# Chunk 3 of each expert's second product as three rounded passes, its halves made by VectorE

**Trace summary.** How to read it: one execution, slowest core, us unless ns; L and a number is a source line. 1 busy time by engine, 2 the same in 40 slices (tenths; PEclk the granted TensorE clock), 3 DMA queues, 4 the chain that set the end, 5 groups by cost and what they waited for, 6 DMA issues and landing times.

```text
span 235.9 us, 3295 instructions; the slowest of 8 cores (232.1 to 235.9 us)
## 1 busy us (share of the span) xinstructions
PE 220.2 (93%) x1221; PEld 138.0 (58%) x1221; DVE 110.7 (47%) x278; ACT 132.6 (56%) x201; POOL 45.8 (19%) x49
## 2 busy tenths in 40 slices
PE   8679998979999899999999999999988899999993
PEld 8455874746565555755666556455448766653342
DVE  1977717254283651541632524522037677666112
ACT  4615557577867568579677685675520160054650
POOL 7150220222224122322232224224020000000000
PEclk9965999999999999999999999999999999999999
DMA  4796065020208202113422031010000000000000
GB/s 118 136 336 251 6 264 225 0 67 26 89 0 269 89 0 89 38 54 103 168 89 89 4 89 56 35 47 0 0 0 0 3 0 0 0 3 0 1 3 24
DMA packets 7205, 16.33 MB, mean 69 GB/s; under 512 B 899, under 2 KB 1924, under 8 KB 6676
## 3 DMA queue, kind: packets, MB, share of 16 engines
q1 hardware_dynamic: 6724, 15.50, 19.4%
q10 hardware_dynamic: 464, 0.61, 1.4%
HBM read 15.95 MB, written 0.16 MB: 68 GB/s over the span
## 4 chain that ended last, share of the span: by engine, by line
PE 82%; DVE 8%; DMA 4%; issue 2%; ACT 1%; SPq 1%; ACTq 0%
PE ps L970 24%; PE ps L955 6%; PE ps L957 6%; PE ps L956 6%; DMA wt_cls<-in_wt_cls 4%; PE ps L1064 4%; PE ps L1206 3%; PE ps L1243 3%; PE ps L1254 2%; PE ps L1036 2%; PE ps L1078 2%; PE ps L1037 2%; DVE mx L840 2%; PE ps L1061 2%; PE ps L1018 1%
## 5 line engine op out<-in xcount | busy, mean ns | idle before, releaser
L970 PE MATMUL ps<-hid_f,w_f 128*128 128x512 f32 x128 | 67.3, 611 | 2.5 <-issue 2.3
L440 ACT ACTIVATE hid_f<-ps,cols 128x512 f32<-128x512 f32 x64 | 42.5, 677 | 30.4 <-PE ps L957 30.2
L955 PE MATMUL ps<-xh_t,w_l 128*128 128x512 f32 x64 | 44.4, 694 | 0.0
L366 POOL TENSOR_TENSOR w_l<-w_f,w_h 128x512 fp32r<-128x512 f32 x16 | 21.4, 1337 | 72.5 <-ACT w_h L391 72.5
L429 ACT ACT_TABLE_LOAD x26 | 33.4, 1283 | 0.5
L384 POOL TENSOR_TENSOR acc<-acc,prod 128x512 f32<-128x512 f32 x14 | 17.7, 1268 | 54.0 <-DVE prod L647 54.0
L739 DVE STREAM_TRANSPOSE turned<-ps 128x192 f32<-128x192 f32 (+1 forms) x12 | 4.3, 361 | 48.0 <-PE ps L1078 48.0
L970 PEld LDWEIGHTS ps<-hid_f,w_f 128*128 128x128 f32 x128 | 21.4, 189 | 9.1 <-issue 6.2
L957 PE MATMUL ps<-xl_t,w_h 128*128 128x512 f32 x64 | 25.7, 402 | 0.0
L956 PE MATMUL ps<-xh_t,w_h 128*128 128x512 f32 x64 | 25.6, 400 | 0.0
L955 PEld LDWEIGHTS ps<-xh_t,w_l 128*128 128x128 f32 x64 | 12.4, 194 | 13.2 <-issue 12.2
(11 more groups left out here) (226 smaller groups left out, 315.2 us busy)
## 6 DMA issues: line engine op xcount, KB each, us to landing
w_f<-in_w SPq DMA_DIRECT2D x32, 256.0 KB, 2.9
gate_b<-gates_scratch SPq DMA_DIRECT2D x4, 1024.0 KB, 6.0
cb<-in_c_b SPq DMA_DIRECT2D x1, 960.0 KB, 11.7
wts<-in_wts SPq DMA_DIRECT2D x1, 672.0 KB
turns<-in_c_rope SPq DMA_DIRECT2D x1, 512.0 KB, 11.9
x_in<-in_x SPq DMA_DIRECT2D x1, 256.0 KB, 4.4
wt_loc<-in_wt_loc ACTq DMA_DIRECT2D x1, 256.0 KB, 6.0
wt_cls<-in_wt_cls SPq DMA_DIRECT2D x1, 256.0 KB, 10.6
```

The lines of the kernel that those rows point to most:

```text
L366: g.tensor_tensor(w1_l[:, e % 2, :], w1_f[:, e % WBUF, :], w1_h[:, e % 2, :].bitcast(F32), ALU.subtract).then_inc(w1_ready, 1)
L440: ins = nc.scalar.activation(hid_f[:, u % RING, :], bank(H_BANK + u % 2), ACT.Gelu, bias=b1[:, u:u + 1])
L955: mm(dst, w1_l[:, s % 2, fs], xh_t[:, :], start=True, stop=False)
L970: mm(bank(Y_BANK), w2_f[:, s % WBUF, f * P:(f + 1) * P], hid_f[:, u % RING, :], start=f == 0, stop=f == FC - 1).then_inc(chunk_done, 1)
```

**Old kernel.**

| what | value |
|---|---|
| median of 3 runs | 237.57 us |
| the profiled execution | 237.68 us |
| its span, slowest core | 235.9 us |
| spans of the 8 cores | 232.1 to 235.9 us |
| TensorE matmul busy | 220.2 us, 93% |
| VectorE busy | 110.7 us, 47% |
| ScalarE busy | 132.6 us, 56% |
| GpSimd busy | 45.8 us, 19% |
| chain that ended last: TensorE / VectorE / DMA | 82% / 8% / 4% |
| granted TensorE clock, slowest core | 0.977 |

**Task.**

```python
xn = _layernorm(x, axis=-1)
x = x + _L0_attn_ref(xn, ...) + _L0_ffn_ref(xn, ...)     # attention and experts
xn = _layernorm(x, axis=-1)
x = x + _L1_attn_ref(xn, ...) + _L1_ffn_ref(xn, ...)

# _L0_ffn_ref
logits = -dist2 + jnp.einsum('bld,ed->ble', x, rw) + rb
topv, topi = jax.lax.top_k(logits, TOP_K)
w = jax.nn.softmax(topv, axis=-1)
hidden = jax.nn.gelu(jnp.einsum('bld,efd->blef', x, w1) + b1, approximate=False)
exp_out = jnp.einsum('blef,edf->bled', hidden, w2) + b2
sel = jnp.take_along_axis(exp_out, topi[..., None], axis=2)
fused = jnp.sum(w[..., None] * sel, axis=2)
```

**Change tried.** For chunk 3 of every expert's second product the fp32 product becomes three passes of rounded type (low weights by high hidden, high by high, high by low). VectorE makes the halves: at the start of group s, behind the gating of expert s-2, it rounds chunk 3 of the second weights of expert s-1 and of the hidden layer, and subtracts for the low halves. The halves of the weights have two buffers, those of the hidden layer three slots. Chunks 0 to 2 stay as they were.

```diff
+SPLIT_EARLY = (3,)
+SPLIT_LATE = ()
+SPLIT_CHUNKS = tuple(sorted(SPLIT_EARLY + SPLIT_LATE))
+NSP = len(SPLIT_CHUNKS)
+HSLOTS = 3
...
-        hid_h = sb("hid_h", [P, FC, S], F32R)
-        hid_l = sb("hid_l", [P, FC, S], F32R)
+        w2_h, w2_l = (sb(n, [P, 2, NSP * P], F32R) for n in ("w2_h", "w2_l"))
+        hid_h, hid_l = (sb(n, [P, HSLOTS, S], F32R) for n in ("hid_h", "hid_l"))
...
+            def split_w2(s):
+
+                dve.wait_ge(w2_arrived[s % WBUF], 16 * (s // WBUF + 1))
+                if s >= 2:
+                    dve.wait_ge(chunk_done, (s - 1) * FC)
+                for k, f in enumerate(SPLIT_CHUNKS):
+                    ins = v.tensor_copy(w2_h[:, s % 2, k * P:(k + 1) * P], w2_f[:, s % WBUF, f * P:(f + 1) * P])
+                ins.then_inc(w2_high, 1)
+                dve.wait_ge(w2_high, s + 1)
+                for k, f in enumerate(SPLIT_CHUNKS):
+                    ins = v.tensor_tensor(w2_l[:, s % 2, k * P:(k + 1) * P], w2_f[:, s % WBUF, f * P:(f + 1) * P],
+                                          w2_h[:, s % 2, k * P:(k + 1) * P].bitcast(F32), ALU.subtract)
+                ins.then_inc(w2_ready, 1)
+
+            def split_hidden(s, f):
+
+                u, at = s * FC + f, half_slot(s, f)
+                dve.wait_ge(gelu_done, u + 1)
+                if s * NSP + SPLIT_CHUNKS.index(f) >= HSLOTS:
+                    back = s * NSP + SPLIT_CHUNKS.index(f) - HSLOTS
+                    dve.wait_ge(chunk_done, back // NSP * FC + SPLIT_CHUNKS[back % NSP] + 1)
+                v.tensor_copy(hid_h[:, at, :], hid_f[:, u % RING, :]).then_inc(hid_high, 1)
+                dve.wait_ge(hid_high, split_count(s, f))
+                v.tensor_tensor(hid_l[:, at, :], hid_f[:, u % RING, :], hid_h[:, at, :].bitcast(F32), ALU.subtract
+                                ).then_inc(hid_low, 1)
...
                 if s >= 2:
                     gated(s - 2)
+                if s:
+                    split_w2(s - 1)
+                    for f in SPLIT_EARLY:
+                        split_hidden(s - 1, f)
...
             gated(E - 2)
+            split_w2(E - 1)
+            for f in SPLIT_EARLY:
+                split_hidden(E - 1, f)
...
-                pe.wait_ge(gelu_done, u + 1)
-                mm(bank(Y_BANK), w2_f[:, s % WBUF, f * P:(f + 1) * P], hid_f[:, u % RING, :], start=f == 0, stop=f == FC - 1
-                   ).then_inc(chunk_done, 1)
+                if f in SPLIT_CHUNKS:
+                    pe.wait_ge(w2_ready, s + 1)
+                    pe.wait_ge(hid_low, split_count(s, f))
+                    k, at = SPLIT_CHUNKS.index(f), half_slot(s, f)
+                    high, low = (w[:, s % 2, k * P:(k + 1) * P] for w in (w2_h, w2_l))
+                    mm(bank(Y_BANK), low, hid_h[:, at, :], start=f == 0, stop=False)
+                    mm(bank(Y_BANK), high, hid_h[:, at, :], start=False, stop=False)
+                    mm(bank(Y_BANK), high, hid_l[:, at, :], start=False, stop=f == FC - 1).then_inc(chunk_done, 1)
+                else:
+                    pe.wait_ge(gelu_done, u + 1)
+                    mm(bank(Y_BANK), w2_f[:, s % WBUF, f * P:(f + 1) * P], hid_f[:, u % RING, :], start=f == 0,
+                       stop=f == FC - 1).then_inc(chunk_done, 1)
```

More of the change, by code:

```diff
@@ L245, in build @@
             "gam_full tern_ready q1_ready")
+        (w2_high, w2_ready, hid_high, hid_low) = sems("w2_high w2_ready hid_high hid_low")
         (w1_high, w1_ready, h_full, gelu_done, chunk_done, prod_full, acc_done) = sems(
@@ L295, in build, with split_count, last_split, half_slot @@
         N_ZEROED = 14
+        def split_count(s, f):
+            if f in SPLIT_EARLY:
+                return s * NSP + len(SPLIT_LATE) + SPLIT_EARLY.index(f) + 1
+            return s * NSP + SPLIT_LATE.index(f) + 1
+        def last_split(s):
+            return (s + 1) * NSP
+        def half_slot(s, f):
+            return (s * NSP + SPLIT_CHUNKS.index(f)) % HSLOTS
         @block.sync
@@ L770, in _ @@
                     weight_sums()
+                for f in SPLIT_LATE:
+                    split_hidden(s, f)
                 if s in (4, 5):
```

**Outcome.** The edit saved 0.98% of the run time.

The changed kernel takes 235.36 us, median of 4 runs, against 237.66 us (4 runs) before. The ratio of the two is 0.9902, 95% interval 0.9874 to 0.9931: a gain of 2.3 us. One of the four runs took 257.68 us, in a slower state in which the cores of one die show a lower granted clock (0.852 to 0.932), and the ratio is that of the means of the other three runs and of the four before. All chunks but chunk 3 of each expert, and the whole second layer, are unchanged.

A forecast was written before the change was run, and what follows sets the result against it. The prediction took TensorE to set the time through the expert groups: 237.57 us, less 2.7 us for chunk 3's cheaper passes, plus 0.3 us for a stall in the last group, gives 235.2 us, range 234.0 to 237.0.

The forecast's parts named there:

- The price of the product: Chunk 3 of each expert on TensorE: 0.86 us of fp32 passes removed, 0.69 us of rounded passes added, gain 0.17 us.
- TensorE bounds all sixteen experts: Through the expert groups TensorE works without gaps and sets the time, so 16 experts gain 2.7 us.
- VectorE's four operations fit into its idle time: Behind the gating in each group: four operations, 2.8 us at most, fit where VectorE was idle 4.47 us.
- One stall beside GpSimd: In each group, one VectorE operation beginning together with GpSimd's stalls, 1.3 us allowed; the 4.1 us in all still fit.
- The charge for a stall in the last group, 0.3 us: Last group: halves must be made within the six passes of chunks 0 to 2, 2.6 us; a stall costs 0.3 us.

**Why the prediction was right, and which terms were mis-sized.**

The main cause of the 2.3 us (235.36 against 237.66 us, ratio 0.9902, interval 0.9874 to 0.9931) is that chunk 3 of an expert's second product holds TensorE 0.16 us less as three rounded passes than as one fp32 product, and TensorE bounds the time in all groups but two. With only TensorE's passes changed, and halves made once, for expert 0, the kernel gained the same (ratio 0.9897, interval 0.9846 to 0.9948); with only VectorE's halves added, and the fp32 product kept, it gained nothing (237.01 against 236.99 us, ratio 0.9992, interval 0.9970 to 1.0014). A gating is VectorE's step that closes an expert's sum and frees its bank; the stretches below run from one gating to the next, on core 1.

- **The price of the product.** The prediction took it from the spacing of successive passes: two fp32 passes at 0.43 us against three rounded ones at 0.23, 0.17 us an expert. This held. Thirteen of the fourteen stretches up to the gating of expert 14 are shorter by 0.13 to 0.17 us, twelve of them with VectorE's stalls as before. The records' own lengths, 1.02 us for the two and 0.39 or 0.40 for each of the three, would have made the change a loss. The kernel with one pass in place of three confirms the 0.23: two passes fewer shortened an ordinary group by 0.46 us.
- **TensorE bounds all sixteen experts.** The sum was 16 x 0.17 = 2.7 us. This step failed in the two groups in which VectorE also rounds weights of the second layer: there VectorE works without a gap in the last 1.9 us up to the gating, and TensorE waits for it. In the three stretches around these groups TensorE's waits behind the gating were none before, 0.5 us with the change and 1.4 us with one pass in place of three. The first of the two stretches stayed at 10.01 us. The second fell by 0.16 us all the same, by luck: a multiplication of VectorE that GpSimd holds up there took 1.02 us in place of 1.18. With one pass in place of three, 1.38 us less of TensorE's work over the three stretches gave only 0.30 us. The prediction saw that these groups had less room for new work of VectorE; it did not see that a gain of TensorE could not be cashed there even without new work.
- **VectorE's four operations fit into its idle time.** This held: all four take 2.7 us, stall included, and so less than the 2.8 us allowed for them before any stall, because the 128x128 operations took 0.22 and 0.29 us when undisturbed.
- **One stall beside GpSimd.** The step allowed 1.3 us a group for it, from a single row. It was 1.1 us: the low half of the weights took 1.39 us in the median and 0.29 us alone. That it came in 14 of the 16 groups cost nothing outside the last one, as the kernel with only VectorE's halves added shows.
- **The charge for a stall in the last group, 0.3 us.** It was mis-sized: 0.09 us. The stretch from the gating of expert 14 to the second layer is 7.13 us with the change, 7.04 us when VectorE makes no late halves, and again 7.04 us when the last weights are rounded before the gating.

The misses nearly cancel, and that is luck: two experts' gain was lost (0.32 us), one shorter stall gave 0.16 back, and the last group cost 0.09 instead of 0.3 us. From the terms as measured, 14 x 0.16 and 0.16 less 0.09 is 2.3 us, with 0.16 us for expert 0 taken from the others.

The Trainium skill, in "FP8 and Floating Point Precision", section "TensorE Precision Notes", counts a true fp32 product as four passes. The traces agree roughly: two records of 0.43 us, 0.86 us in all, are 3.7 rounded passes of 0.23 us, so three rounded passes come out cheaper, by 0.17 us in spacing and 0.16 us in the stretches.

**What to carry to other kernels.**

Price a product on a busy TensorE by the distance between starts, not by the length of its record: here 0.86 against 0.69 us gave the right sign, and the lengths the wrong one. Count the groups in which the engine that you relieve really ends last; where another engine runs without a gap up to the hand-over, a small saving turns into a wait, and what then moves is which operations of other engines collide. Adding 38 us of work to VectorE was free here because it fell into waits that were longer than the work; its cost, 0.09 us, stood in the last group, where the halves were wanted soonest.

**What the runs showed of the hardware.**

A VectorE operation with two inputs in SBUF that begins beside one of GpSimd's was held until GpSimd's had ended. The low half of the weights ran from 88.58 to 89.98 us, GpSimd's addition from 88.55 to 89.82, where 0.29 us would do. When the small subtraction was moved away, the next one, of 128x512, collided (1.64 instead of 0.69 us), so the delay follows whichever meets GpSimd. The length can be worked out: in these two and in four held multiplications of the attention's normalisation (1.18, 1.02, 0.62 and 0.93 us, where 0.21 would do), the held operation ends at GpSimd's end plus its own undisturbed length less 0.14 us. For the first that is 89.82 + 0.29 - 0.14 = 89.97.

Which of two that begin together is held can go either way. The multiplication of another group, after the change, on core 1 and then on core 0:

```profile
148.48 1.28 POOL L385 TENSOR_TENSOR w_l<-w_f,w_h 128x512 fp32r<-128x512 f32 x1 [3.22 <-ACT w_h L410]
148.48 1.31 DVE L787 TENSOR_TENSOR scaled<-turned,rs 128x16 f32<-128x16 f32 x1
...
146.94 1.33 POOL L385 TENSOR_TENSOR w_l<-w_f,w_h 128x512 fp32r<-128x512 f32 x1 [3.21 <-ACT w_h L410]
146.95 0.17 DVE L787 TENSOR_TENSOR scaled<-turned,rs 128x16 f32<-128x16 f32 x1
```

On core 0 VectorE's was not held, GpSimd's took 0.05 us longer, and the stretch was 0.29 us shorter than on core 1.

The Trainium skill, "GPSIMD Engine Reference", section "1. Specifications", says that GpSimd's SBUF interfaces are shared with VectorE, with contention for VectorE instructions of two SBUF inputs or in a two-port mode. For two inputs the traces agree, with 1.39 against 0.29 us. Of operations with one input, a transpose that began 0.21 us into a GpSimd subtraction took its usual 0.38 us (84.35 us, core 1 after the change); no run here isolates the two-port mode. GpSimd's additions, which the new subtractions run into, lost nothing: they took 1268 ns in the mean before and 1270 ns after.
